# Merging eight low-part compares into one two-input operation, and writing the wide f16 compare to 49 rows with a pitch of 16

### What is the reference?

```python
# layer 0: relational messages, then residual and layer norm
msg = sum over r of where(rel_type == r, feat[src] @ rel_emb[r], 0) * edge_weight[:, None]
x = _layernorm(x + jax.ops.segment_sum(msg, dst, num_segments=6250))
# layer 1
att = jax.nn.sigmoid(x[src] @ W_att[:d] + x[dst] @ W_att[d:] + b_att)
messages = (x[src] @ W_msg + b_msg) * att
aggregated = jax.ops.segment_sum(messages, dst, num_segments=num_nodes)
# then a GRU cell of aggregated and x, batch norm, residual and layer norm
```

### Which lines change?

The eight low-part compares of a group become one two-input compare of 8 x 128 columns: the counting row is repeated over the tiles, and each tile's f32 word is repeated over 128 columns. Its output has two buffers of eight tiles, and it waits until all counts up to the group before the last are made. The wide mask's slot grows to 49 rows of 16 f16 values, of which the tile's width (8 to 14) is written; the compare reads one run of 49 x width values and writes 49 rows, and the count matmul reads these rows. Before, both sides were one run.

```diff
+KEY_PITCH = max(TILE_WIDTH) + 2
...
-        space = sb("space", [P, 14732])
+        space = sb("space", [P, 15526])
...
-        key_hot = part(HOT_SLOTS * KEYS // 2).bitcast(F16).rearrange("p (s n) -> p s n", s=HOT_SLOTS)
-        lo_hot = part(HOT_SLOTS * P // 2).bitcast(F16).rearrange("p (s n) -> p s n", s=HOT_SLOTS)
+        key_hot = part(HOT_SLOTS * BLOCKS * KEY_PITCH // 2).bitcast(F16)\
+            .rearrange("p (s h w) -> p s h w", s=HOT_SLOTS, w=KEY_PITCH)
+        lo_hot = part(2 * TILES * P // 2).bitcast(F16).rearrange("p (s t n) -> p s t n", s=2, t=TILES)
...
-                    keys = slice(c * BANK_BLOCKS * width, (c * BANK_BLOCKS + blocks) * width)
...
-                        to[:, 0:blocks, TILE_START[t]:TILE_START[t] + width], lo_hot[:, slot, :],
-                        key_hot[:, slot, keys].rearrange("p (h w) -> p h w", h=blocks),
+                        to[:, 0:blocks, TILE_START[t]:TILE_START[t] + width], lo_hot[:, g % 2, t, :],
+                        key_hot[:, slot, c * BANK_BLOCKS:c * BANK_BLOCKS + blocks, 0:width],
...
-                    v.tensor_scalar(key_hot[:, slot, cols], key_iota[:, cols], word(of_pair, n, 0, t), None, ALU.is_equal)
-                    v.tensor_scalar(lo_hot[:, slot, :], key_iota[:, 0:P], word(of_pair, n, 1, t), None, ALU.is_equal)\
+                    if t == 0:
+                        if n >= 2:
+                            dve.wait_ge(counts_made, (n - 1) * BANKS)
+                        lows = of_pair[:, 1, columns(n % 2, TILES)].rearrange("p (t e) -> p t e", e=1)
+                        every_lo = key_iota[:, 0:P].rearrange("p (t e) -> p t e", t=1)
+                        v.tensor_tensor(lo_hot[:, n % 2, :, :], every_lo.broadcast_to((P, TILES, P)),
+                                        lows.broadcast_to((P, TILES, P)), ALU.is_equal)
+                    v.tensor_scalar(key_hot[:, slot, :, 0:TILE_WIDTH[t]], key_iota[:, cols], word(of_pair, n, 0, t), None, ALU.is_equal)\
                      .then_inc(hot_made, 1)
```

### Where does the old version spend its time?

The page is one execution under the profiler, slowest core; times in us unless marked ns, Lnnn a source line. Parts: engine busy times, 40 slices in busy tenths (PEclk is TensorE's granted clock), DMA queues, the critical chain, the costliest instruction groups (busy, mean ns, idle before and its releaser), DMA issues. The chain is left out here.

```text
span 2408.3 us, 43127 instructions
## 1 busy us (share of the span) xinstructions
PE 2012.2 (84%) x13511; PEld 1472.9 (61%) x13511; DVE 1926.3 (80%) x6615; ACT 1223.6 (51%) x2430; POOL 1592.9 (66%) x1621
## 2 busy tenths in 40 slices
PE   2877778778787888988889898989889998989996
PEld 2666666666666666666656666666656655545555
DVE  6877778769697898978778888989888776867766
ACT  2333434335364555555355555555656564657545
POOL 4777777777777777777777777767767777730000
PEclk9888889889899999999899999999999999999998
DMA  5544434345354555555455556556565655554401
GB/s 114 165 130 120 138 112 138 118 117 146 110 147 129 151 145 158 144 145 146 116 159 142 153 136 160 142 141 166 140 159 153 146 140 136 151 127 127 105 1 54
DMA packets 433039, 320.56 MB, mean 133 GB/s; under 512 B 268061, under 2 KB 380017, under 8 KB 432182
## 3 DMA queue, kind: packets, MB, share of 16 engines
q1 hardware_dynamic: 377334, 209.34, 31.1%
q0 software_dynamic: 51584, 105.75, 17.7%
q10 hardware_dynamic: 3892, 2.71, 0.6%
HBM read 214.17 MB, written 103.47 MB: 132 GB/s over the span
## 5 line engine op out<-in xcount | busy, mean ns | idle before, releaser
L730 POOL DMA_INDIRECT space<-in_x,index x1612 | 1591.4, 987 | 545.2 <-issue 477.7
L1020 PE MATMUL psum<-space 128*128 128x182 f16 (+9 forms) x6448 | 840.1, 248 | 156.2 <-DVE space L1374 108.2
L1020 PEld LDWEIGHTS psum<-space 128*128 128x128 f16 x6448 | 587.3, 110 | 471.9 <-issue 192.2
L1039 PE MATMUL psum<-space 128*128 128x112 f32 (+4 forms) x3224 | 675.9, 304 | 141.9 <-DMA space<-in_x,index 141.1
L1095 PE MATMUL psum<-factors,messages 128*128 128x481 f32 (+1 forms) x1568 | 752.3, 580 | 22.3 <-DVE factors L1396 20.7
L1373 DVE TENSOR_SCALAR space<-key_iota,hot_words 128x686 f16<-128x686 f16 (+4 forms) x1548 | 590.6, 382 | 140.0 <-PE psum L1020 139.8
L804 ACT ACTIVATE space<-psum 128x481 f16<-128x481 f32 (+1 forms) x808 | 438.1, 548 | 499.8 <-PE psum L1020 489.1
L1039 PEld LDWEIGHTS psum<-space 128*128 128x128 f32 x3224 | 554.8, 216 | 219.0 <-DMA space<-in_x,index 163.3
L1396 DVE TENSOR_TENSOR factors<-psum,counts_in 128x481 f32<-128x481 f32 (+1 forms) x784 | 485.0, 637 | 102.0 <-ACT psum L838 52.7
L838 ACT ACTIVATE psum<-wide,messages 128x481 f32<-128x481 f32 (+1 forms) x784 | 492.8, 648 | 103.2 <-DVE factors L1396 100.7
L1357 DVE TENSOR_SCALAR space<-iota,select_words 128x112 f32<-128x112 f32 (+4 forms) x1548 | 498.1, 341 | 0.0
(11 more groups left out here) (152 smaller groups left out, 871.3 us busy)
## 6 DMA issues: line engine op xcount, KB each, us to landing
count_table<-space SPq DMA_DIRECT2D x202, 453.2 KB
counts_in<-count_table SPq DMA_DIRECT2D x51, 841.8 KB
counts_in<-count_table SPq DMA_DIRECT2D x90, 360.8 KB
space<-in_x,index POOLq DMA_INDIRECT x1612
counts_in<-count_table SPq DMA_DIRECT2D x14, 481.0 KB
counts_in<-count_table SPq DMA_DIRECT2D x7, 453.2 KB
x_table<-xt_ring SPq DMA_DIRECT2D x49, 64.0 KB, 1.6
space<-x_table SPq DMA_DIRECT2D x1, 3136.0 KB, 11.9
```

Source lines behind the costliest of these rows:

```text
L730: pool.indirect_dma_start(out=gathered[:, s, t, :], out_offset=None, in_=x, in_offset=bass.IndirectOffsetOnAxis(ap=index[:, tile:tile + 1] ...
L1020: last = nc.tensor.matmul(to[:, 0:blocks, TILE_START[t]:TILE_START[t] + width], lo_hot[:, slot, :], key_hot[:, slot, keys].rearrange("p (h ...
L1039: nc.tensor.matmul(to[:, :, TILE_START[t]:TILE_START[t] + width], gathered[:, s, t, :], select[:, n % SELECT_SLOTS, 0:RELS * width].rearra ...
```

### How fast was the old version?

| What | Value |
|---|---|
| median of 3 runs | 2412.5 us |
| the profiled execution's own time, its span | 2410.34 us, 2408.3 us |
| PE busy | 2012.2 us (84%) |
| DVE busy | 1926.3 us (80%) |
| POOL busy (1612 gathers at L730, mean 987 ns) | 1592.9 us (66%) |
| ACT busy | 1223.6 us (51%) |
| wide compares, L1373 | x1548, 590.6 us, mean 382 ns |
| low compares, L1374 | x1548, 416.2 us, mean 269 ns |
| count matmuls, L1020 | x6448, 840.1 us, mean 248 ns |
| granted TensorE clock | 0.941 of full speed |

### What happened to the run time?

The kernel now needs 3.1% more time.

The kernel after the change takes 2487.4 us (median of 4 runs, 2482.3 to 2490.3) against 2413.6 us of the kernel before on the same chip: ratio 1.0307, 95% interval 1.0271 to 1.0343. It is slower by 3%, or 74 us. The 2412.5 us above were the median of the first three runs of the kernel before; this one has a fourth.

What follows compares the result with a forecast made beforehand. The prediction took VectorE to become the pacer from 500 to 1000 us, with later additions partly fitting its idle time. It added 45 us for the first half and 20 us for the rest: 2412 + 65, about 2475 us, range 2395 to 2570.

Steps and rivals of the forecast that it cites:

- The uneven forms, with an odd count of rows, halve the wide compare's rate: Wide compare on VectorE, written to 49 rows: half of 0.28 ns a column's speed, adding 1.3 us a group, 268 us over 202.
- Merging the eight low compares is almost even: Low compares on VectorE: eight occupy 1.3 us per group, the merged two-input one of 1024 columns about 1.2 us.
- From 500 to 1000 us VectorE becomes the pacer: Stretch with 64 groups counted: 85 us more VectorE work against 77 us idle, so VectorE sets the pace there.
- If the wide compare keeps its rate, about 2405 us: Strongest rival, not slower: wide compare keeps its rate in the new form, VectorE's load stays level; about 2405 us, chance 0.25.
- VectorE's added load, priced at 65 us: Stretch of the whole kernel from VectorE's extra work: 45 us for the first half and 20 us for the rest.
- The forecast's other rival: Wide compare on VectorE falls to one column per 1.04 ns, 3.6 us more per group; about 3000 us, chance 0.08.

### Why the time was forecast well and its cause only in part

**What the forecast said.** About 2475 us, 2395 to 2570, slower: the wide compare, written to 49 rows, would run at half its rate, VectorE would become the pacer of the first half, and merging the eight low compares of a group would be almost even. Measured: 2487.4 us against 2413.6 us.

**The main cause.** The merged low compare reads two tensors in SBUF for 1.2 us, and a GpSimd gather that begins in its first 1.0 us ends only 0.8 us after it; a gather takes 0.94 us undisturbed and was seen to take up to 2.16 us so. With the merged compare replaced by one of about the same length with one tensor input (which leaves out the low masks that the counts need), the changed kernel took 2428.3 us in place of 2487.4: 59 of the 74 us. The second cause is the wide compare's halved rate, and it counts for little where the gathers are held. With that one-input compare, full rate took 2371.8 us and half rate 2428.3, 57 us more. With two, full rate took 2476.9 us (one run in place of rows) or 2483.1 (50 rows in place of 49) and half rate 2487.4, 4 to 10 us more.

**Where it lands.** GpSimd was full before: from 500 to 1000 us its gathers took 383 us and the 0.30 us between them 384 x 0.30 = 115 us, together 498 of 500. So the sweep over the edges goes at the gathers' pace. Adding what the groups of the gathers show in each kernel (their durations, their issue time, their waits, the first of them for the indices before the first gather) gives the time at which the last gather ends, and its shift is that of the whole kernel. Spans are those of the profiled executions, so the whole change shows 80 us where the medians differ by 74:

| Kernel | gathers, mean | sum of gathers | + issue | + waits for PE | + first wait | total | to before | span to before |
|---|---|---|---|---|---|---|---|---|
| before | 987 ns | 1591.4 | 477.7 | 38.6 | 28.9 | 2136.6 | | |
| merge alone | 1044 ns | 1683.4 | 486.1 | 4.9 | 29.1 | 2203.5 | +67 | +63 |
| wide rows alone | 952 ns | 1534.1 | 459.9 | 210.8 | 28.0 | 2232.8 | +96 | +97 |
| whole change | 1019 ns | 1642.6 | 474.7 | 69.8 | 29.0 | 2216.1 | +80 | +80 |
| whole change, 50 rows | 1048 ns | 1689.5 | 480.4 | 10.7 | 28.5 | 2209.1 | +73 | +69 |
| merge alone, one input | 966 ns | 1557.5 | 478.2 | 31.4 | 28.1 | 2095.2 | -41 | -43 |
| merge alone, two inputs on the same 992 columns | 1034 ns | 1666.8 | 484.0 | 7.0 | 28.0 | 2185.8 | +49 | +48 |
| whole change, one input | 951 ns | 1532.7 | 463.3 | 130.6 | 29.4 | 2156.0 | +19 | +20 |

In the whole change, 51 us come from longer gathers and 31 us from waits for TensorE, which itself waits for VectorE's masks (its count matmuls for 135 us, 108 before). The two do not add: the merge alone costs 64 us, the wide rows alone 96 us, both 74 us. With the merged compare, GpSimd waits 70 us for TensorE in place of 211 us with the wide rows alone; that held gathers give VectorE time to catch up fits this, but no run shows it by itself. And the gathers are shorter beside the half-rate wide compare than beside the full-rate one (952 against 987 ns with the small low compares, 1019 against 1044 to 1048 ns with the merged one).

**"The uneven forms, with an odd count of rows, halve the wide compare's rate": right.** It went from 0.28 to 0.51 ns a column. With 50 rows at the same pitch it ran at 0.33 ns a column, and before the change 539 columns, one run on both sides, took 370 ns where they take 514 with 49 rows. The Trainium skill ("Vector Engine (DVE) Microarchitecture Reference", section 5.1) states that both ports serve a single source only if the outermost counts are both even or equal. The rates of these three forms agree with it. The term was somewhat too large: 268 us were forecast, 1548 compares at 142 ns more are 220 us, and with 50 rows VectorE was busy for 193 us less than with 49.

**"Merging the eight low compares is almost even": right for VectorE, wrong for the kernel; this is the step that failed.** The merged compare occupies VectorE for 1.13 us against 1.3 us of eight small ones, and with the merge alone its busy time fell by 23 us. The kernel still took 2476.9 us. The forecast priced the merged compare by VectorE's own time, and not by what it does to the engine beside it. The row that it priced it from was the product that reads one of its inputs from PSUM, and that one leaves the gathers alone: 43 that began within 0.45 us of its start took 0.94 or 0.95 us. The Trainium skill ("GPSIMD Engine Reference", section 1, Specifications) says of GpSimd's SBUF interfaces that they are "Shared with VectorE (contention with DVE instructions in a 2-port perf mode or with two SBUF inputs)". On two inputs in SBUF the runs agree: with a compare of 992 columns the kernel took 2371.8 us with one input (gathers 966 ns) and 2469.4 us with two (1034 ns). On the other case they show only that the gathers took 987 ns beside the wide compare at 0.28 ns a column and 952 ns beside it at 0.51.

**"From 500 to 1000 us VectorE becomes the pacer": wrong as said.** In that stretch VectorE was busy for 454 of 500 us after the change, and GpSimd was full with 388 + 370 x 0.30 = 499 us. The forecast compared busy times (423 us of VectorE, 383 of GpSimd before the change) and left out the 0.30 us that follow each gather, so GpSimd seemed to have 500 - 383 = 117 us that it did not have.

**"If the wide compare keeps its rate, about 2405 us": wrong.** Both kernels that had the merged compare and the full rate took 2476.9 and 2483.1 us. That the total of 2475 us came out near is luck, as two errors met: the held gathers were left out (51 us of longer gathers), and VectorE's added load, priced at 65 us, shows as only 31 us more of the gathers' waits for TensorE. The forecast's other rival, a wide compare at 1.04 ns a column, did not come; its price of 3.6 us a group is 727 us over 202 groups and so about 3140 us, not the 3000 given, unless part of it fits into idle time.

### What carries over to other kernels?

While GpSimd issues gathers, a VectorE instruction with two tensor inputs in SBUF can cost more than its own time: price it by the gathers that begin inside it, each of which ends only 0.8 us after it. Before calling an engine free, add the issue time between its instructions to its busy time. When an f16 operation with one input reads one run and writes rows, try an even count of rows (here one row that nobody reads took 193 us off VectorE's busy time), or keep both sides one run. Test two parts of a change apart, since here each hid much of the other.

### What did the runs show of the hardware that was not expected?

- A gather of 128 rows is sensitive only near its beginning. In the six windows of the whole change 63 gathers began 0.2 to 1.2 us before a merged compare and took 0.94 to 0.98 us. In the run with the merge alone a gather from 902.11 us was not lengthened by a merged compare that began at 902.30 us, while one that began 0.17 us after a compare took 1.86 us:

```profile
902.11 0.94 POOL L731 DMA_INDIRECT space<-in_x,index  x1 [0.30 <-issue]
...
908.55 1.86 POOL L731 DMA_INDIRECT space<-in_x,index  x1 [0.30 <-issue]
```

```profile
902.30 1.22 DVE L1379 TENSOR_TENSOR space<-key_iota,hot_words 128x1024 f16<-128x1024 f16 x1
...
908.38 1.21 DVE L1379 TENSOR_TENSOR space<-key_iota,hot_words 128x1024 f16<-128x1024 f16 x1
```

- The compare is not lengthened by either (1.22 and 1.21 us): here only the gather pays. In the six windows of the whole change all merged compares took 1.19 to 1.23 us.
- An f16 compare at half rate leaves the gathers alone: with the wide rows alone, none of 448 gathers in six windows of 100 us exceeded 1.15 us, where 27 of 467 did before the change, with the same compare at full rate.
- The f32 compare with one input left the gathers that began under it alone while it ran as long as the two-input compare (1236 ns for 992 columns): in the whole change with it, 53 of 53 took 0.94 or 0.95 us.
- A product with one input in PSUM and one in SBUF did not hold gathers either: 43 of 43 took 0.94 or 0.95 us.
